# Causal masks of an attention block: from TensorE matmuls to GpSimd selects

## The chip, the cores and the metric

The kernel runs on one core of one Trainium2 chip. The metric is the device time of one execution in microseconds (us); lower is better. The engines are named as in the profile: PE is TensorE (PEld its weight loads), DVE is VectorE, ACT is ScalarE, POOL is GpSimd, SP is SyncE, which here only issues DMAs.

## The reference

The input is x, 4 x 256 x 512 float32 (four batch rows, 256 tokens, width 512). The output is x + attention(xn) * silu(ffn(xn)), with xn the layer norm of x.

```python
qkv = hidden_states @ qkv_w + qkv_b            # 32 heads of 16, rope on q and k
scores = jnp.einsum('bqhd,bkhd->bhqk', q, k) * scale
scores = scores + (1.0 - causal) * MASK_VAL    # MASK_VAL = -66504
probs = jax.nn.softmax(scores, axis=-1)
ctx = jnp.einsum('bhqk,bkhd->bqhd', probs, v).reshape(b, s, e)
return ctx @ out_w + out_b
...
delta = jnp.einsum('te,teo->to', gates, all_deltas)   # top 2 of 4 LoRA experts
x = x + s * _silu(delta)
```

## The kernel before, in words

Everything is one program whose five instruction streams walk the same list of steps, ORDER, and each engine takes from a step what is its own. `plan` (L86) makes the list: each step has a tick written by hand (ATTENTION, ROW, FIRST, SECOND, LAST, L38 to L83), and the list is sorted by tick. Each engine runs its instructions strictly in that order, so a step's place in the list is its place in every engine's queue.

The attention is tiled in units of 4 heads of one batch row (32 units); two units are a pair, so there are 16 pairs, numbered 0 to 15, each at 100 ticks from the last. The steps of one pair:

- `row` (six per pair, L752): scores with queries on the partitions, one PSUM bank of 128 x 512 per step, two banks in turn. Step n with n % 3 == 0 holds four heads x 128 keys (the first 128 queries); the others hold two heads x 256 keys. First a mask matmul (L767, `tri_row` x `mask_id`, the triangle's values for the 128 x 128 diagonal block of each head), then one matmul per head (L771).
- on DVE in the same step, L617: the maximum over keys of each head and query, read from PSUM (L623).
- `msplit` (L625): when all six maxima of a pair are there, DVE splits the negated maxima into three bf16 parts (L632 to L635, one after the other). `mt` (L775): PE transposes them (L779), ACT copies the result to `m_rows` (L480) and issues a DMA that writes it as three more rows into `stack` (L485), so that the next score matmuls subtract the maximum.
- `tt` (six per pair, L782): the scores again, with keys on the partitions: a mask matmul (L796, `tri_col` x `mask_id`) and one matmul per head (L800); the first `tt` of a pair waits for the DMA of `m_rows`. ACT writes the exponentials to `probs` (L497). Two PSUM banks in turn: `tt` n waits for the exponentials of n - 2.
- `pv` (two per pair, L804): probabilities times values, with a column of ones for the sum (16 matmuls, L823), which wait for the exponentials of the unit; `ov`: ACT copies the result (L508).

Around this the list holds the projections (`proj`, three fp32 passes per k at L712 to L714), the rope (DVE L594 and L596, then an addition on POOL, L417), transposes and splits of q and k (`qkt`: PE L749, ACT L454, DVE L611 to L615; `stack`: DMAs by SP), and per batch row the normalisation (`otok`, `ctxt`), the gates, the experts (`delta`) and the output projection (`wo`). These borrow three other PSUM banks in turn. POOL builds the constant masks at the start (L368 to L394).

In the text, the period of pair k is the time from the start of the first `tt` of pair k - 1 to the start of the first `tt` of pair k.

## Time and profile before

| | us |
|---|---|
| median of 3 runs (lowest, highest) | 272.05 (270.95, 274.22) |
| the profiled execution | 271.67 |
| span of its profile, first to last instruction | 269.9 |

The profiled execution's time holds some 1.8 us around the span. Its mean granted TensorE clock is 0.977 of full speed. Busy time of an engine is the union of its instructions; matmuls are pipelined, so the time that one matmul really takes on PE is read from one start to the next.

### The profile page before, as it was taken

How to read it: one execution, taken by the hardware profiler on the slowest of the kernel's cores; microseconds unless marked ns; L12 is line 12 of the kernel's file. 1: busy time of each engine (PE TensorE's matmuls, PEld its weight loads, DVE VectorE, ACT ScalarE, POOL GpSimd, SP SyncE). 2: the span in 40 equal slices, each digit the busy share in tenths (PEclk: the TensorE clock that was granted, in tenths of full speed). 3: DMA queues.
4: the chain of work that ended last, by engine and by line, in shares of the span. 5: the costliest groups of instructions: out<-in, count | busy, mean ns of one | idle time of the engine just before them, and what ended most of it. 6: DMA issues, size and time to landing. Idle time of an engine off the chain costs nothing.

```text
span 269.9 us, 5523 instructions
## 1 busy us (share of the span) xinstructions
PE 242.4 (90%) x1984; PEld 179.6 (67%) x1984; DVE 186.1 (69%) x426; ACT 110.8 (41%) x230; POOL 53.1 (20%) x66
## 2 busy tenths in 40 slices
PE   0698889979968789999999999999999989999993
PEld 0586777757644467778768687687777746766572
DVE  4867975673696974679959666599866578954361
ACT  3522341014643550355544343064736255644720
POOL 7264513613000111320001213110010100010103
PEclk9999799988998999999999999999999999999998
DMA  6992036665105465600332655300515665000001
GB/s 236 326 344 96 5 59 101 104 104 89 23 8 95 74 104 93 102 8 1 65 58 43 132 94 112 59 0 14 87 26 117 103 132 88 4 32 14 39 0 78
DMA packets 15144, 22.03 MB, mean 82 GB/s; under 512 B 4366, under 2 KB 4750, under 8 KB 15118
## 3 DMA queue, kind: packets, MB, share of 16 engines
q1 hardware_dynamic: 14542, 21.49, 37.4%
q8 instruction: 16, 0.26, 0.4%
q10 hardware_dynamic: 576, 0.21, 0.3%
q14 instruction: 10, 0.08, 0.1%
HBM read 6.73 MB, written 2.10 MB: 33 GB/s over the span
## 4 chain that ended last, share of the span: by engine, by line
PE 77%; DVE 8%; POOL 4%; DMA 4%; issue 3%; ACT 3%; POOLq 0%; ACTq 0%; DVEq 0%
PE misc_bank L712 12%; PE misc_bank L713 11%; PE misc_bank L714 11%; PE o_bank L823 8%; PE t_bank L800 7%; PE row_bank L771 6%; PE t_bank L796 5%; PE row_bank L767 5%; DMA stack<-m_rows 4%; PE misc_bank L719 3%; PE misc_bank L832 2%; PE misc_bank L749 1%; PE misc_bank L839 1%; DVE mx L623 1%; PE misc_bank L779 1%
## 5 line engine op out<-in xcount | busy, mean ns | idle before, releaser
L623 DVE TENSOR_REDUCE mx<-row_bank 128x2 f32<-128x512 f32 (+1 forms) x96 | 64.2, 684 | 23.3 <-PE row_bank L771 23.0
L497 ACT ACTIVATE probs<-t_bank 128x512 f32<-128x512 f32 x96 | 55.1, 597 | 32.4 <-PE t_bank L800 29.1
L712 PE MATMUL misc_bank<-w_hi,x_hi 128*128 128x512 f32 (+2 forms) x128 | 49.1, 383 | 1.4 <-DVE x_lo L582 1.0
L713 PE MATMUL misc_bank<-w_lo,x_hi 128*128 128x512 f32 (+2 forms) x128 | 45.6, 356 | 0.0
L714 PE MATMUL misc_bank<-w_hi,x_lo 128*128 128x512 f32 (+2 forms) x128 | 45.4, 355 | 0.0
L800 PE MATMUL t_bank<-stack 99*128 99x256 bf16 (+1 forms) x256 | 37.4, 247 | 0.0
L771 PE MATMUL row_bank<-stack 96*128 96x128 bf16 (+1 forms) x256 | 37.0, 249 | 0.0
L796 PE MATMUL t_bank<-mask_id,tri_col 128*128 128x256 bf16 (+1 forms) x96 | 30.1, 314 | 4.0 <-DMA stack<-m_rows 3.7
L767 PE MATMUL row_bank<-mask_id,tri_row 128*128 128x256 bf16 (+1 forms) x96 | 30.5, 317 | 2.2 <-DVE mx L623 2.2
L424 POOL TENSOR_TENSOR fin<-fin,xs 128x512 f32<-128x512 f32 x8 | 10.2, 1273 | 107.2 <-DVE fin L704 107.2
L417 POOL TENSOR_TENSOR qk_rot<-qk_rot,rope_sin_part 128x512 f32<-128x512 f32 x16 | 20.5, 1281 | 49.1 <-DVE rope_sin_part L596 49.1
L712 PEld LDWEIGHTS misc_bank<-w_hi,x_hi 128*128 128x128 f32 x128 | 25.6, 200 | 4.8 <-issue 1.2
L823 PE MATMUL o_bank<-probs,v_ones 128*17 128x128 f32 (+1 forms) x512 | 27.5, 334 | 0.0
L714 PEld LDWEIGHTS misc_bank<-w_hi,x_lo 128*128 128x128 f32 x128 | 25.2, 197 | 3.0
L508 ACT ACTIVATE o_t<-o_bank 128x256 f32<-128x256 f32 x32 | 12.3, 384 | 35.8 <-PE o_bank L823 35.8
L713 PEld LDWEIGHTS misc_bank<-w_lo,x_hi 128*128 128x128 f32 x128 | 25.4, 198 | 2.3
L800 PEld LDWEIGHTS t_bank<-stack 99*128 99x128 bf16 x256 | 22.6, 98 | 5.4
L771 PEld LDWEIGHTS row_bank<-stack 96*128 96x128 bf16 x256 | 22.7, 99 | 5.1
L594 DVE TENSOR_TENSOR qk_rot<-misc_bank,rope_t 128x512 f32<-128x512 f32 x16 | 11.1, 691 | 19.2 <-PE misc_bank L719 19.0
L823 PEld LDWEIGHTS o_bank<-probs,v_ones 128*17 128x17 f32 x512 | 11.9, 98 | 14.7 <-issue 6.8
L480 ACT ACTIVATE m_rows<-misc_bank 24x256 bf16<-24x256 bf16 x16 | 5.9, 367 | 28.1 <-PE misc_bank L779 28.1
L767 PEld LDWEIGHTS row_bank<-mask_id,tri_row 128*128 128x128 bf16 x96 | 9.3, 96 | 11.7 <-issue 9.4
(108 smaller groups left out, 350.4 us busy)
## 6 DMA issues: line engine op xcount, KB each, us to landing
stack<-parts SPq DMA_DIRECT2D x192, 64.0 KB, 2.4
stack<-in_w_all SPq DMA_DIRECT2D x4, 512.0 KB, 4.4
out<-fin SPq DMA_DIRECT2D x8, 256.0 KB, 2.3
xs<-in_x SPq DMA_DIRECT2D x3, 512.0 KB, 10.5
stack<-in_w_all SPq DMA_DIRECT2D x2, 580.0 KB, 6.8
probs<-in_w_out SPq DMA_DIRECT2D x2, 512.0 KB, 9.4
xs<-in_x SPq DMA_DIRECT2D x2, 256.0 KB, 3.0
ctx_n<-in_experts_b SPq DMA_DIRECT2D x2, 128.0 KB, 9.6
```

The lines of the kernel that those rows point to most:

```text
L417: pool.tensor_tensor(qk_rot[:, t, w, :], qk_rot[:, t, w, :], rope_sin_part[:, r % 2, :], ALU.add).then_inc(rope_done, 1)
L497: nc.scalar.activation(probs[:, n % 6, :], t_bank[n % 2][:, :], ACT.Exp, scale=SCALE).then_inc(exp_done, 1)
L508: nc.scalar.activation(o_t[:, u, :], o_bank[:, 0:S], ACT.Copy).then_inc(o_copied, 1)
L623: dve.tensor_reduce(m[:, t, h0:h1], row_bank[n_ % 2][:, :].rearrange("p (h n) -> p h n", h=h1 - h0), AX.X, ALU.max).then_inc(row_max, 1)
L712: pe.matmul(bank, hi, rhs_hi, start=(k == 0), stop=False)
L713: pe.matmul(bank, hi, rhs_lo, start=False, stop=False)
L714: last = pe.matmul(bank, lo, rhs_hi, start=False, stop=False)
L767: pe.matmul(bank[:, :, t * P:(t + 1) * P], tri_row[:, :], mask_id[:, :].unsqueeze(1).broadcast_to([P, len(heads), P]), start=True, stop=False,
L771: last = pe.matmul(bank[:, j, :], stack[0:96, 0, 4 * u + h, t * P:(t + 1) * P], stack[0:96, 1, 4 * u + h, 0:width], start=False, stop=True ...
L796: pe.matmul(bank[:, :, 0:P], tri_col[:, :], mask_id[:, :].unsqueeze(1).broadcast_to([P, len(heads), P]), start=True, stop=False, skip_grou ...
L800: last = pe.matmul(bank[:, j, :], stack[0:99, 1, 4 * u + h, kb * P:(kb + 1) * P], stack[0:99, 0, 4 * u + h, q0:S], start=False, stop=True, ...
L823: last = pe.matmul(o_bank[32 * h:32 * h + D + 1, kb * P:S], v_ones[:, b % 2, kb, 8 * h + u, :], probs[:, n % 6, at:at + width], start=(kb ...
```

## The change

The mask matmuls L767 and L796 go, with `mask_id`, `tri_row` and `tri_col`. The first matmul of a bank starts its accumulation instead. What is masked is masked later:

- `tt`: POOL clears the masked part of the exponentials in SBUF (an affine select over the 128 x 128 diagonal block of each head: 128 x 256 elements in a step of two heads, 128 x 512 in one of four), and `pv` waits for POOL instead of ACT.
- `row`: three new steps take the place of DVE's read from PSUM. `rcopy`: ACT copies the bank to `scores` in SBUF (three buffers); the PE step `row` n now waits for the copy n - 2, where it waited for the maximum n - 2. `rmask`: POOL selects over the diagonal blocks (128 x 512 elements with four heads, 128 x 256 with two). `rmax`: DVE takes the maximum from SBUF.
- `msplit` moves from tick 63 to 74 and `mt` from 89 to 97; all other ticks stay, and apart from the new steps and these two the sorted list is the same.

```diff
 ATTENTION = {
     ("row", 0): -10, ("row", 1): -4, ("row", 2): 17, ("row", 3): 32, ("row", 4): 40, ("row", 5): 58,
-    ("msplit",): 63, ("mt",): 89, ("tt", 0): 123, ("tt", 1): 134, ("tt", 2): 140, ("tt", 3): 165,
+    ("rcopy", 0): -8, ("rcopy", 1): -1, ("rcopy", 2): 20, ("rcopy", 3): 35, ("rcopy", 4): 44, ("rcopy", 5): 61,
+    ("rmask", 0): -7, ("rmask", 1): 0, ("rmask", 2): 21, ("rmask", 3): 36, ("rmask", 4): 45, ("rmask", 5): 62,
+    ("rmax", 0): 3, ("rmax", 1): 9, ("rmax", 2): 29, ("rmax", 3): 44, ("rmax", 4): 53, ("rmax", 5): 70,
+    ("msplit",): 74, ("mt",): 97, ("tt", 0): 123, ("tt", 1): 134, ("tt", 2): 140, ("tt", 3): 165,
     ("pv", 0): 171, ("ov", 0): 174, ("tt", 4): 174, ("tt", 5): 174, ("pv", 1): 204, ("ov", 1): 206,
 }
...
+        scores = sb("scores", [P, NSC, 512])
...
-            masked(mask_id, MASK_ID, ALU.is_equal, -1, 1).then_inc(masks_ready, 1)
-            masked(tri_row, MASK_TRI, ALU.is_gt, -1, 1).then_inc(masks_ready, 1)
-            masked(tri_col, MASK_TRI, ALU.is_gt, 1, -1).then_inc(masks_ready, 1)
...
+                if kind == "rmask":
+                    n_ = step[1]
+                    heads, t = (4, 0) if n_ % 3 == 0 else (2, 1)
+                    own = scores[:, n_ % NSC, :].rearrange("p (h n) -> p h n", h=heads)[:, :, t * P:(t + 1) * P]
+                    pool.wait_ge(row_copied, n_ + 1)
+                    pool.affine_select(out=own, in_=own, compare_op=ALU.is_ge, fill=MASK / SCALE, base=0,
+                                       pattern=[[0, heads], [-1, P]], channel_multiplier=1).then_inc(row_masked, 1)
+                if kind == "tt":
+                    N = step[1]
+                    heads = 4 if N % 3 == 2 else 2
+                    own = probs[:, N % 6, :].rearrange("p (h n) -> p h n", h=heads)[:, :, 0:P]
+                    pool.wait_ge(exp_done, N + 1)
+                    pool.affine_select(out=own, in_=own, compare_op=ALU.is_ge, fill=0.0, base=0,
+                                       pattern=[[0, heads], [1, P]], channel_multiplier=-1).then_inc(causal_done, 1)
...
+                if kind == "rcopy":
+                    n = step[1]
+                    act.wait_ge(row_full, n + 1)
+                    if n >= NSC:
+                        act.wait_ge(row_max, n - NSC + 1)
+                    nc.scalar.activation(scores[:, n % NSC, :], row_bank[n % 2][:, :], ACT.Copy).then_inc(row_copied, 1)
...
-                if kind == "row":
+                if kind == "rmax":
...
-                    dve.wait_ge(row_full, n_ + 1)
-                    dve.tensor_reduce(m[:, t, h0:h1], row_bank[n_ % 2][:, :].rearrange("p (h n) -> p h n", h=h1 - h0),
+                    dve.wait_ge(row_masked, n_ + 1)
+                    dve.tensor_reduce(m[:, t, h0:h1], scores[:, n_ % NSC, :].rearrange("p (h n) -> p h n", h=h1 - h0),
                                       AX.X, ALU.max).then_inc(row_max, 1)
...
-                        pe.wait_ge(row_max, n - 1)
+                        pe.wait_ge(row_copied, n - 1)
...
-                    pe.matmul(bank[:, :, t * P:(t + 1) * P], tri_row[:, :],
-                              mask_id[:, :].unsqueeze(1).broadcast_to([P, len(heads), P]), start=True, stop=False,
-                              skip_group_check=True)
...
-                                         stack[0:96, 1, 4 * u + h, 0:width], start=False, stop=True,
+                                         stack[0:96, 1, 4 * u + h, 0:width], start=(j == 0), stop=True,
...
-                    pe.matmul(bank[:, :, 0:P], tri_col[:, :],
-                              mask_id[:, :].unsqueeze(1).broadcast_to([P, len(heads), P]), start=True, stop=False,
-                              skip_group_check=True)
...
-                    pe.wait_ge(exp_done, 3 * U + 3)
+                    pe.wait_ge(causal_done, 3 * U + 3)
```

The sorted list in the period of pair 12, before and after (a step's number behind the slash; `row` 75 to 77 are rows 3 to 5 of pair 12, `row` 78 to 80 rows 0 to 2 of pair 13):

```
before: tt/66 row/75 tt/67 otok/2/0/0 tt/68 row/76 row/77 msplit/12 tt/69 pv/22 ov/22 tt/70 tt/71
        mt/12 row/78 row/79 pv/23 ov/23 row/80 tt/72
after:  tt/66 rmax/74 row/75 tt/67 rcopy/75 rmask/75 otok/2/0/0 tt/68 row/76 rcopy/76 rmax/75 rmask/76
        rmax/76 row/77 rcopy/77 rmask/77 tt/69 rmax/77 pv/22 ov/22 tt/70 tt/71 msplit/12 row/78 rcopy/78
        rmask/78 row/79 mt/12 rcopy/79 rmask/79 rmax/78 pv/23 ov/23 rmax/79 row/80 rcopy/80 rmask/80 tt/72
```

The same for pair 6, whose period also holds the output projection of batch row 0 (pairs 10 and 14 are alike); the list after:

```
tt/30 rmax/38 row/39 tt/31 ctxt/0/0/0 rcopy/39 ctxt/0/0/1 rmask/39 delta/0/1 tt/32 row/40 rcopy/40 rmax/39
rmask/40 rmax/40 row/41 rcopy/41 rmask/41 tt/33 wo/0/0/0 rmax/41 pv/10 ov/10 tt/34 tt/35 msplit/6 wo/0/0/1
wo/0/0/2 row/42 wo/0/0/3 rcopy/42 rmask/42 row/43 ctxt/0/1/0 mt/6 rcopy/43 rmask/43 rmax/42 pv/11 ov/11
rmax/43 row/44 rcopy/44 rmask/44 tt/36
```

Before, `mt/6` stood ahead of `row/42 wo/0/0/3 row/43 ctxt/0/1/0`.

## Rows read from the trace of the kernel before

**Rows 1.** The page, part 1: busy us of each engine, share, instructions.

```profile
PE 242.4 (90%) x1984; PEld 179.6 (67%) x1984; DVE 186.1 (69%) x426; ACT 110.8 (41%) x230; POOL 53.1 (20%) x66
```

**Rows 2.** Stages: start:end and length in us, busy us by engine, PEclk, DMA.

```profile
98.00:215.00 117.00, 117.00 (x1006) 88.53 (x1005) 85.20 (x201) 50.93 (x112) 17.02 (x16) 1.00 0.37 66
215.00:250.00 35.00, 33.80 (x341) 22.84 (x343) 25.07 (x73) 19.08 (x41) 1.27 (x1) 1.00 0.26 55
```

**Rows 3.** The page, part 4: the chain that ended last, shares by line.

```profile
PE misc_bank L712 12%; PE misc_bank L713 11%; PE misc_bank L714 11%; PE o_bank L823 8%; PE t_bank L800 7%; PE row_bank L771 6%; PE t_bank L796 5%; PE row_bank L767 5%; DMA stack<-m_rows 4%; PE misc_bank L719 3%; PE misc_bank L832 2%; PE misc_bank L749 1%; PE misc_bank L839 1%; DVE mx L623 1%; PE misc_bank L779 1%
```

**Rows 4.** Groups by line and form: the row masks (count, busy us, mean ns).

```profile
L767 PE MATMUL row_bank<-mask_id,tri_row 128*128 128x256 bf16 x64 | 18.1, 283 | 1.0 <-DVE mx L623 1.0
L767 PE MATMUL row_bank<-mask_id,tri_row 128*128 128x512 bf16 x32 | 12.3, 385 | 1.2 <-DVE mx L623 1.2
```

**Rows 5.** Timeline around the first `tt` of pair 5: start, length in us.

```profile
131.21 0.27 PE L796 MATMUL t_bank<-mask_id,tri_col 128*128 128x256 bf16 x1
131.32 0.38 PE L800 MATMUL t_bank<-stack 99*128 99x256 bf16 x2
131.54 0.38 PE L767 MATMUL row_bank<-mask_id,tri_row 128*128 128x512 bf16 x1
131.74 0.60 ACT L497 ACTIVATE probs<-t_bank 128x512 f32<-128x512 f32 x1
131.76 0.39 PE L771 MATMUL row_bank<-stack 96*128 96x128 bf16 x4
```

**Rows 6.** The chain in order of time: start, us (pair 3; last, one `pv`).

```profile
94.10 0.29 PE misc_bank L779 x2
94.41 0.38 ACT m_rows L480
94.81 2.73 DMA stack<-m_rows
97.59 0.28 PE t_bank L796
...
140.97 0.78 PE o_bank L823 x16
```

**Rows 7.** Timeline, PE: first `tt` of pairs 6, 11, 12, 15.

```profile
142.01 0.27 PE L796 MATMUL t_bank<-mask_id,tri_col 128*128 128x256 bf16 x1
...
213.36 0.27 PE L796 MATMUL t_bank<-mask_id,tri_col 128*128 128x256 bf16 x1
...
221.66 0.28 PE L796 MATMUL t_bank<-mask_id,tri_col 128*128 128x256 bf16 x1 [1.15 <-DMA stack<-m_rows]
...
250.25 0.28 PE L796 MATMUL t_bank<-mask_id,tri_col 128*128 128x256 bf16 x1
```

**Rows 8.** Groups by line and form: prices on ACT and DVE.

```profile
L497 ACT ACTIVATE probs<-t_bank 128x512 f32<-128x512 f32 x96 | 55.1, 597 | 32.4 <-PE t_bank L800 29.1 <-POOL wo_lo L412 2.3
L623 DVE TENSOR_REDUCE mx<-row_bank 128x2 f32<-128x512 f32 x64 | 43.0, 683 | 7.4 <-PE row_bank L771 7.4
L454 ACT ACTIVATE parts<-misc_bank 128x512 bf16<-128x512 f32 x16 | 9.6, 598 | 14.2 <-PE misc_bank L749 14.0
L632 DVE TENSOR_SCALAR m_parts<-mx 128x16 bf16<-128x16 f32 x16 | 4.5, 280 | 0.4
L635 DVE TENSOR_TENSOR m_parts<-m_rest,m_parts 128x16 bf16<-128x16 f32 x16 | 2.8, 175 | 0.5
```

**Rows 9.** Groups by line and form: POOL's select and a 512-element write.

```profile
L387 POOL MEMSET pick_rows<- 128x512 f32 x1 | 0.5, 527 | 0.0
L382 POOL TENSOR_SCALAR_AFFINE_SELECT ident<-ident 128x128 f32<-128x128 f32 x1 | 0.3, 294 | 0.1
```

**Rows 10.** Timeline at the split of pair 0: POOL's rope addition, L632.

```profile
55.80 1.26 POOL L417 TENSOR_TENSOR qk_rot<-qk_rot,rope_sin_part 128x512 f32<-128x512 f32 x1 [2.52 <-DVE rope_sin_part L596]
56.35 0.74 DVE L632 TENSOR_SCALAR m_parts<-mx 128x16 bf16<-128x16 f32 x1
```

**Rows 11.** Waits: waiter, released by: us in total, times, longest.

```profile
PEld o_bank L823 <- ACT probs L497: 1.9, 6, 0.4
```

More of the change, by code:

```diff
@@ L97, in plan @@
             kind, i = name[0], name[1:]
-            if kind in ("row", "tt"):
+            if kind in ("row", "rcopy", "rmask", "rmax", "tt"):
                 step = (kind, 6 * s + i[0])
@@ L140, in bass_attention_times_silu_lora @@
     MID = (H - VCUT) * D
-    MASK_ID = 163.0
-    MASK_TRI = MASK / SCALE / MASK_ID
-    assert NT == 2 and WC == 3 * E + ER + NE and MASK_TRI == -1632.0
+    NSC = 3
+    assert NT == 2 and WC == 3 * E + ER + NE
     ORDER = plan(NB, NU)
@@ L202, in bass_attention_times_silu_lora @@
         ident_b = sb("ident_b", [P, P], BF16)
-        mask_id = sb("mask_id", [P, P], BF16)
-        tri_row = sb("tri_row", [P, P], BF16)
-        tri_col = sb("tri_col", [P, P], BF16)
         ln_st = sb("ln_st", [P, NT, 6])
@@ L271, in bass_attention_times_silu_lora @@
         stack_in = [sem(f"stack_in{u}") for u in range(NU)]
-        row_full, row_max = sem("row_full"), sem("row_max")
+        row_full, row_copied, row_masked = sem("row_full"), sem("row_copied"), sem("row_masked")
+        row_max = sem("row_max")
         mp_ready = sem("mp_ready")
         m_in = [sem("m_in0"), sem("m_in1")]
-        t_full, exp_done = sem("t_full"), sem("exp_done")
+        t_full, exp_done, causal_done = sem("t_full"), sem("exp_done"), sem("causal_done")
         o_full, o_copied = sem("o_full"), sem("o_copied")
@@ L757, in _ @@
                     pe.wait_ge(stack_in[u], 96 * (b + 1))
-                    if n == 0:
-                        pe.wait_ge(masks_ready, 4)
                     if n >= 2:
-                        pe.wait_ge(row_max, n - 1)
+                        pe.wait_ge(row_copied, n - 1)
                     heads = range(4) if i == 0 else range(2 * i - 2, 2 * i)
@@ L777, in _ @@
                     pe.wait_ge(mp_ready, s + 1)
+                    if s == 0:
+                        pe.wait_ge(masks_ready, 1)
                     for t in range(NT):
@@ L795, in _ @@
                     bank = t_bank[n % 2][:, :].rearrange("p (h n) -> p h n", h=len(heads))
-                    pe.matmul(bank[:, :, 0:P], tri_col[:, :],
-                              mask_id[:, :].unsqueeze(1).broadcast_to([P, len(heads), P]), start=True, stop=False,
-                              skip_group_check=True)
                     for j, h in enumerate(heads):
                         last = pe.matmul(bank[:, j, :], stack[0:99, 1, 4 * u + h, kb * P:(kb + 1) * P],
-                                         stack[0:99, 0, 4 * u + h, q0:S], start=False, stop=True,
+                                         stack[0:99, 0, 4 * u + h, q0:S], start=(j == 0), stop=True,
                                          skip_group_check=True)
```

## The prediction

> **What bounds the kernel now.** I read the page's busy line first [rows 1]: PE 90%, the next engine DVE 69%; ACT and POOL have room in total. The stages say where that holds [rows 2]: from 98 to 215 us PE is busy in all of 117 us, DVE in 85, ACT in 51, POOL in 17. The chain agrees [rows 3]: nearly all of its long shares are PE lines, the two mask matmuls among them with 5% each, and only one foreign entry stands high, the DMA of `m_rows` with 4%. So PE's work bounds the middle, and the one place where PE waits in a pattern is the first `tt` of a pair, for that DMA. In order of time [rows 6] this chain is: `mt` 94.10, ACT's copy, the DMA of 2.73 us, `tt` at 97.59, which is 3.49 us from `mt` to `tt`. PE has to fill these 3.49 us from what the list puts between the two steps, or stand.
>
> **What is removed.** A mask matmul occupies PE from its start to the next start: 0.11 us with 256 columns (131.21 to 131.32) and 0.22 with 512 (131.54 to 131.76) [rows 5]; the mean durations of 283 and 385 ns [rows 4] overlap with what follows. Of `row` there are 64 and 32 [rows 4], of `tt` as many by the code: 128 x 0.11 + 64 x 0.22 = 28.2 us of PE, 1.76 per pair. If all of it came off the end, the profiled 271.67 would be 243.5.
>
> **What is added.** ACT: 96 copies of 128 x 512 from PSUM, priced by L454, also a copy from PSUM, at 0.60 [rows 8], 57 us in all; ACT goes from 111 to 168. DVE: the same 96 maxima at 0.68 [rows 8], read from SBUF; not shown, I take the same price (half of it would be the lower end, and nothing much hangs on it). POOL: 192 selects, of 256 elements (128 times) or 512 (64 times). The trace has one select only, of 128 elements in 0.29 [rows 9]. Lower end: 256 for that same 0.29, and 512 for 0.53, what POOL took to write as many [rows 9]. Upper end: in proportion to 0.29, that is 0.59 and 1.18. I take the middle, 0.44 and 0.85, since the row's fixed part isn't known; POOL then gains 128 x 0.44 + 64 x 0.85 = 111 us less some 1.5 of set-up, and stands near 163. In sum all four engines would fit under 243. But the engines work in list order, and there are loops.
>
> **Loop one: from `mt` to `tt`.** The 3.49 us stay. `mt` moves behind two or more PE steps that stood between it and `tt`, and the masks between them go too. For seven pairs (1, 2, 3, 6, 10, 12, 14) the list leaves one `pv` (0.78 [rows 6]) and one `row` (0.22, the two matmuls of 0.11 in [rows 5]): 1.0 us, so PE stands some 2.4 us. Pairs 4, 5, 8, 9 and 13 have one or two small steps more and stand about 1.5 to 1.9; pair 0 some 2.8; pairs 7, 11 and 15 have three quarters to all of an output projection tile there and don't stand. That is about 28 us of waits. Today, by the same count, it is about 8; the row of pair 12 shows one of them, 1.15 us [rows 7]. So some 20 of the 28 us come back here alone.
>
> **Loop two: from `tt` to `mt`.** In a stretch without projections PE soon waits for others. Pair 12, from its list: first `tt` at 0; its exponentials start at 0.42 (0.53 in [rows 5], less the mask). ACT then has exp, exp, copy, exp, copy, copy in that order, 6 x 0.60, done at 4.0. POOL has select, select, select of `row` 75 (0.85, to 3.15), of `tt` 68 (0.85, to 4.0), then `row` 76 and, released by ACT's last copy, `row` 77, to 4.9. DVE's last maximum is done at 5.9 (two in a row, 0.68 each), the split (0.28 and three of 0.175 [rows 8]) at 6.7, `mt` 6.8, and with 3.49 the next `tt` at 10.3. PE itself needs less than 6 of these 10.3 us. Today the period is 221.66 - 213.36 = 8.30 [rows 7], so it loses 2.0. By the lower price of the select it comes to 9.5, by the upper to 11.1.
>
> **The other periods**, each in the same way, against today's:
> - Pairs 13 and 15 have the same loop, 10.3 to 10.4; today 12 to 15 take 28.59 together [rows 7], of which 14 takes about what 6 takes. Loss 1.7 and 1.2.
> - Pair 6: 142.01 - 131.21 = 10.80 [rows 5, 7], all PE, 9.0 without masks. Loop one adds 2.4; `row` 41 waits for the copy of `row` 39, which stands third on ACT, about 1; `pv` 10 waits for the select of `tt` 32 behind ACT's copies and tanh and POOL's selects, about 0.9; some 0.5 of this overlaps. 12.8, so 2.0 lost; the same for 10 and 14: 6.0.
> - Pairs 4, 8, 5, 9 (projections in plenty): 1.8 saved, 1.5 to 1.9 given back in loop one, DVE full in 5 and 9: 0.
> - Pairs 7 and 11: 1.8 saved, 0.3 lost: -1.5 each.
> - Pairs 1 to 3, already bound by DVE and the chain: +0.2 together. Rows wait for ACT's copies instead of DVE's maxima, which gains in 2; the longer path loses in 3.
> - Up to the first `tt`: +0.5. Less set-up on POOL (-0.3) and five or so row masks (-0.6); against it, the last select of pair 0 queues behind the rope addition that runs to 57.06 [rows 10]: 57.06 + 0.44 + 0.68 = 58.2 where the split starts at 56.35 today (+1.8), though the split's first operation then isn't blocked for 0.46 of its 0.74 (below).
> - The tail: `pv` 30 and 31 wait for a four-head select behind the exponentials, which they follow directly today (six such waits of at most 0.4 [rows 11]): 0.85 and a hop, less the masks: +0.9.
>
> Sum: 0.5 + 0.2 + 0 - 3.0 + 6.0 + 4.9 + 0.9 = +9.5. 271.67 + 9.5 = **281 us**; the profiled execution is 0.4 below the median of 272.05, within its spread.
>
> **POOL and DVE side by side.** While POOL's rope addition ran to 57.06, DVE's L632 took 0.74 instead of its mean 0.28, and ended right after it [rows 10, 8]. With POOL three times as busy, the split's operations and those on q and k can be held up by half a select each. I put 0 to 4 us on this and only in the range. The Trainium skill ("SBUF — State Buffer", section "Who interferes with whom") has the rule for it: a DVE operation that uses two ports or two SBUF inputs and a GpSimd operation exclude each other for a whole instruction, while a reduction never contends. The trace agrees, with 0.74 against 0.28. By the rule the maxima are safe, but each of ten tight splits could wait for about 0.4, and the sum would be 285.
>
> **Rivals.**
> 1. Faster: the row path hides. If copies, selects and maxima come early enough for PE never to wait for them, only loop one stays: -28.2 + 20 = -8, and the time is about **262** (264 with the tail). It decides at pair 12: ACT's and POOL's share of the loop would have to end before PE reaches `mt`, at about 5.9 instead of 6.8 us. For it: PE is 100% busy today, so others have slack in most stretches. Against it: six ACT operations of 0.60 in a row are rows, not guesses.
> 2. Nothing new is waited for at all, the change gives what it removes: 243.5. Against it: the list puts `mt` closer to `tt`.
> 3. GpSimd becomes the bound: the upper price of the select costs 0.8 in each of nine tight periods, with 4 for the shared ports: 281 + 7 + 4 = **292**. For it: a select was never seen at this size. Against: POOL's write of 512 took 0.53, so 1.18 is much.
> 4. No change: the lower price (0.8 less in nine periods, 7 us) and no hold-ups: 274, or 272 with a little overlap that I don't see.
>
> **The numbers.** Forecast 0.55, rival 1 0.15, rival 2 0.03, rival 3 0.15, rival 4 0.12. Faster by over 1% (about what a measurement of this kernel can tell): 0.18; within 1%: 0.12; slower: 0.70. The range takes rival 1 with its tail as the lower end and rival 3 as the upper: 264 to 292; the forecast's own range is 275 to 288.
>
> **What would show it.** Right: PE busy about 214; in the waits, `tt` L800 released by the DMA of `m_rows` with some 25 us in twelve or more places; `pv` released by POOL's select; the period of pair 12 near 10.3, of 7 and 11 shorter than today; the median select of a `row` near 0.44 and 0.85. Wrong: a select near 0.3 and 0.5 (then rival 4 or 1); periods of pairs 6, 10 and 14 under 10.8 (loop one absorbed); waits for ACT's copies absent. TensorE's clock, granted at 0.977 in the mean, may dip where PE stands; I count nothing for it.

## The result: 297.9 us, slower by 9.6%

| | us |
|---|---|
| after, median of 4 runs (lowest, highest) | 297.91 (296.39, 299.69) |
| before, beside it | 271.52 (270.95, 274.22) |
| ratio, 95% interval | 1.0961 (1.0903 to 1.1019) |
| span of the profile after (before) | 295.2 (269.9) |
| mean granted clock after (before) | 0.89 (0.977) |

The forecast was 281.0, in 264 to 292: the sign was right, the size was not, and the time lies above the range. The engines' busy time on the page after, to be held against [rows 1], and the granted clock in 40 slices, after and (last line) before:

```profile
PE 236.2 (80%) x1792; PEld 171.8 (58%) x1792; DVE 197.3 (67%) x426; ACT 156.1 (53%) x326; POOL 143.7 (49%) x252
...
PEclk9999599957965559999997999999979977996999
...
PEclk9999799988998999999999999999999999999998
```

All 192 mask matmuls are gone (1984 to 1792), yet PE is busy only 6.2 us less, and its share fell from 90% to 80%. The shares by engine in the chain that ended last, after and then before ([rows 3] has the lines):

```profile
PE 44%; DVE 24%; issue 10%; POOL 9%; ACT 8%; DMA 3%; ACTq 1%; POOLq 1%; DVEq 0%
...
PE 77%; DVE 8%; POOL 4%; DMA 4%; issue 3%; ACT 3%; POOLq 0%; ACTq 0%; DVEq 0%
```

DVE, POOL and ACT now hold 41% of the chain together, where they held 15%: PE alone no longer bounds the kernel, and the chain runs through the other engines as well. What PE waits for, in the view of waits (us in total, times, longest):

```profile
PE t_bank L814 <- DMA stack<-m_rows: 8.5, 8, 1.7
PE t_bank L814 <- ACT scores L505: 7.2, 4, 2.0
PE misc_bank L796 <- issue: 6.1, 1, 6.1
PE o_bank L837 <- POOL probs L431: 5.0, 11, 0.7
PE misc_bank L796 <- DVE m_parts L655: 4.2, 3, 1.6
PE row_bank L786 <- ACT scores L505: 3.6, 4, 1.9
PE misc_bank L796 <- DVE part_rest L631: 3.0, 2, 1.5
...
PEld t_bank L814 <- DMA stack<-m_rows: 19.4, 12, 2.3
```

L814 is `tt` (L796 and L800 before), L796 now `mt`, L837 `pv`, L786 `row`. The new operations, in the groups by line and form (busy us, mean ns, then the idle time before them):

```profile
L505 ACT ACTIVATE scores<-row_bank 128x512 f32<-128x512 f32 x96 | 57.2, 611 | 46.3 <-PE row_bank L786 34.6 <-ACT m_rows L494 6.1 <-DVE mx L643 3.7
L431 POOL TENSOR_SCALAR_AFFINE_SELECT probs<-probs 128x256 f32<-128x256 f32 x64 | 26.8, 422 | 29.0 <-ACT probs L517 28.3
L423 POOL TENSOR_SCALAR_AFFINE_SELECT scores<-scores 128x256 f32<-128x256 f32 x64 | 26.6, 419 | 28.5 <-ACT scores L505 28.0
L643 DVE TENSOR_REDUCE mx<-scores 128x4 f32<-128x512 f32 x32 | 21.8, 680 | 18.7 <-POOL scores L423 18.6
L431 POOL TENSOR_SCALAR_AFFINE_SELECT probs<-probs 128x512 f32<-128x512 f32 x32 | 21.2, 661 | 2.7 <-ACT probs L517 1.8
L423 POOL TENSOR_SCALAR_AFFINE_SELECT scores<-scores 128x512 f32<-128x512 f32 x32 | 20.4, 638 | 12.4 <-ACT scores L505 12.4
```

Copies (0.61) and maxima (0.68) cost what was forecast; the selects 0.42 and about 0.65, under the 0.44 and 0.85 taken. So the prices of the new operations did not make the loss. The idle columns show where it lies: DVE stood 18.6 us ahead of the four-head maxima, and 41.5 ahead of all, for GpSimd's select.

Where the 25.3 us of span came in, by the forecast's own groups of periods (us, profiled executions; e5 and e14 are runs of below with the same PE list, e14 without GpSimd's select on the scores):

| group | before | after | change | forecast | e5 | e14 |
|---|---|---|---|---|---|---|
| up to the first `tt` | 61.4 | 66.7 | +5.3 | +0.5 | 65.3 | 61.2 |
| pairs 1 to 3 | 36.2 | 40.5 | +4.3 | +0.2 | 39.3 | 37.8 |
| 4, 8, 5, 9 | 67.2 | 70.7 | +3.5 | 0 | 71.7 | 70.5 |
| 7, 11 | 27.0 | 28.3 | +1.3 | -3.0 | 35.2 | 26.8 |
| 6, 10, 14 | 32.4 | 36.0 | +3.6 | +6.0 | 33.1 | 31.7 |
| 12, 13, 15 | 26.1 | 32.7 | +6.6 | +4.9 | 33.5 | 31.2 |
| tail | 19.7 | 20.3 | +0.6 | +0.9 | 20.3 | 20.3 |

The six tight pairs (6, 10, 14, 12, 13, 15) came to 10.2 us where 10.9 were forecast, but as 3.6 and 6.6 where 6.0 and 4.9 were: the sum fits better than its parts. The loss that was not foreseen is in the first four lines: 14.4 us where -2.3 were forecast.

The times below are medians of those executions that lie within 1.5% of the fastest of their kernel; the profiled executions of e1, e7 and e14 are 6, 8 and 4 us above these, and their traces are read for places and not for times.

### The profile page after: what moved, and what is told of

Its sections match the earlier page's. It is cut to its first block, busy times and chain, and to the rows that moved or that the text cites. A ratio compares the mean times of both kernels' runs of the same rounds, so it can differ in the third digit from the quotient of the medians.

```text
span 295.2 us, 5609 instructions
## 1 busy us (share of the span) xinstructions
PE 236.2 (80%) x1792; PEld 171.8 (58%) x1792; DVE 197.3 (67%) x426; ACT 156.1 (53%) x326; POOL 143.7 (49%) x252
## 4 chain that ended last, share of the span: by engine, by line
PE 44%; DVE 24%; issue 10%; POOL 9%; ACT 8%; DMA 3%; ACTq 1%; POOLq 1%; DVEq 0%
PE misc_bank L732 10%; PE misc_bank L733 9%; PE misc_bank L734 9%; DVE mx L643 5%; PE o_bank L837 4%; PE t_bank L814 4%; DVE parts L635 3%; PE row_bank L786 3%; DVE part_rest L631 3%; ACT scores L505 3%; ACT probs L517 3%; POOL scores L423 2%; PE misc_bank L739 2%; POOL probs L431 2%; DVE parts L634 2%
## 5 line engine op out<-in xcount | busy, mean ns | idle before, releaser
L643 DVE TENSOR_REDUCE mx<-scores 128x2 f32<-128x512 f32 (+1 forms) x96 | 64.1, 680 | 41.8 <-POOL scores L423 41.5
L505 ACT ACTIVATE scores<-row_bank 128x512 f32<-128x512 f32 x96 | 57.2, 611 | 46.3 <-PE row_bank L786 34.6
L423 POOL TENSOR_SCALAR_AFFINE_SELECT scores<-scores 128x256 f32<-128x256 f32 (+1 forms) x96 | 46.9, 492 | 40.9 <-ACT scores L505 40.3
L431 POOL TENSOR_SCALAR_AFFINE_SELECT probs<-probs 128x256 f32<-128x256 f32 (+1 forms) x96 | 47.8, 502 | 31.7 <-ACT probs L517 30.1
L814 PE MATMUL t_bank<-stack 99*128 99x256 bf16 (+1 forms) x256 | 40.5, 279 | 17.3 <-DMA stack<-m_rows 8.5
L786 PE MATMUL row_bank<-stack 96*128 96x128 bf16 (+1 forms) x256 | 41.3, 274 | 4.0 <-ACT scores L505 3.6
L814 PEld LDWEIGHTS t_bank<-stack 99*128 99x128 bf16 x256 | 20.6, 108 | 30.9 <-DMA stack<-m_rows 19.4
L837 PE MATMUL o_bank<-probs,v_ones 128*17 128x128 f32 (+1 forms) x512 | 31.3, 364 | 5.0 <-POOL probs L431 5.0
L732 PEld LDWEIGHTS misc_bank<-w_hi,x_hi 128*128 128x128 f32 x128 | 26.8, 209 | 5.0 <-issue 1.3
L786 PEld LDWEIGHTS row_bank<-stack 96*128 96x128 bf16 x256 | 19.6, 108 | 16.8 <-issue 15.1
L837 PEld LDWEIGHTS o_bank<-probs,v_ones 128*17 128x17 f32 x512 | 13.9, 103 | 19.5 <-POOL probs L431 9.4
L614 DVE TENSOR_TENSOR qk_rot<-misc_bank,rope_t 128x512 f32<-128x512 f32 x16 | 11.0, 688 | 14.3 <-PE misc_bank L739 14.3
L468 ACT ACTIVATE parts<-misc_bank 128x512 bf16<-128x512 f32 x16 | 9.6, 609 | 12.3 <-PE misc_bank L769 12.1
```

Source lines behind the costliest of these rows:

```text
L423: pool.affine_select(out=own, in_=own, compare_op=ALU.is_ge, fill=MASK / SCALE, base=0, pattern=[[0, heads], [-1, P]], channel_multiplier= ...
L431: pool.affine_select(out=own, in_=own, compare_op=ALU.is_ge, fill=0.0, base=0, pattern=[[0, heads], [1, P]], channel_multiplier=-1).then_i ...
L505: nc.scalar.activation(scores[:, n % NSC, :], row_bank[n % 2][:, :], ACT.Copy).then_inc(row_copied, 1)
L643: dve.tensor_reduce(m[:, t, h0:h1], scores[:, n_ % NSC, :].rearrange("p (h n) -> p h n", h=h1 - h0), AX.X, ALU.max).then_inc(row_max, 1)
L732: pe.matmul(bank, hi, rhs_hi, start=(k == 0), stop=False)
L786: last = pe.matmul(bank[:, j, :], stack[0:96, 0, 4 * u + h, t * P:(t + 1) * P], stack[0:96, 1, 4 * u + h, 0:width], start=(j == 0), stop=True,
```

## Experiments

**The halves.** e1 moves only `msplit` and `mt` in the kernel before. e2 is the kernel before with the `tt` half alone: GpSimd clears the exponentials, rows stay as they were. e3 is the other half: the kernel after with the `tt` mask matmuls back. e4 is the kernel before without any mask (it leaves out the causal mask).

```diff
@@ e1, on the kernel before @@
-    ("msplit",): 63, ("mt",): 89,
+    ("msplit",): 74, ("mt",): 97,
@@ e2, on the kernel before; e3 is the reverse, on the kernel after @@
+                    pool.wait_ge(exp_done, N + 1)
+                    pool.affine_select(out=own, in_=own, compare_op=ALU.is_ge, fill=0.0, base=0,
+                                       pattern=[[0, heads], [1, P]], channel_multiplier=-1).then_inc(causal_done, 1)
...
-                    pe.matmul(bank[:, :, 0:P], tri_col[:, :],
-                              mask_id[:, :].unsqueeze(1).broadcast_to([P, len(heads), P]), start=True, stop=False,
...
-                    pe.wait_ge(exp_done, 3 * U + 3)
+                    pe.wait_ge(causal_done, 3 * U + 3)
@@ e4, on the kernel before @@
-                    pe.matmul(bank[:, :, t * P:(t + 1) * P], tri_row[:, :],
...
-                    pe.matmul(bank[:, :, 0:P], tri_col[:, :],
...
```

> The kernel before with nothing but the two moved ticks (msplit 74, mt 97). Theory A (the loss comes from the list: mt now stands so near the first tt of its pair that TensorE has to wait for the DMA): 275 to 279, and the DMA of m_rows releases the first tt in ten or more pairs. Rival B (the loss comes from the longer row path and the clock, the ticks are harmless): 270 to 273.

> The kernel before, its ticks and its row masks on TensorE, but the masks of tt taken from TensorE and the exponentials cleared by GpSimd. If the half on tt is harmless and the row path carries the loss: 14 us of TensorE go, some come back as waits of pv for the select: 260 to 266. Rival (GpSimd's selects, by their waits and the ports that they share with VectorE, carry the loss): 272 or more.

> The changed kernel with the masks of tt back on TensorE and no selects on the exponentials; the row path and the ticks as changed. If the row path carries the loss: 290 to 302, no faster than the whole change by more than its selects' waits. Rival (the loss is shared out evenly, or is the selects' on the exponentials): 285 or less.

> The kernel before without any mask matmul and with nothing in their place (it leaves the causal mask out, so the attention is not causal); ticks as before. If TensorE's columns are what bounds the kernel before: 28 us go less the waits that come up at mt and the first tt (8 to 12 us): 251 to 257. Rival (the loops of the other engines bind already, or the clock falls when TensorE stands): 262 or more.

Measured (in brackets the ratio to the kernel before, run beside it, and its 95% interval): e1 286.4 (1.0575, 1.0494 to 1.0655), e2 268.5 (0.9915, 0.9872 to 0.9959), e3 295.4 (1.0855, 1.0767 to 1.0942), e4 259.1 (0.9523, 0.945 to 0.9595). So the row half, with its two ticks, makes the loss, and the `tt` half by itself gains 0.8%: e2 is faster than both kernels. Only e3 fell in a range that was set for it: e1 cost more than either of its theories allowed, e2 lies between its two, and so does e4. Taking all masks off with nothing in their place is worth 12.4 us at this list, where the forecast began with 28.2. The page of e4 says why, in its first line:

```profile
PE 218.0 (85%) x1792; PEld 158.7 (62%) x1792; DVE 184.6 (72%) x426; ACT 108.6 (42%) x230; POOL 52.1 (20%) x66
```

PE is busy 24.4 us less than in [rows 1], but the span falls only from 269.9 to 256.1: PE stands 10.6 us more. It waits 6.6 us for the split (3.5 before), 5.5 for the DMA of `m_rows` (3.7), 3.4 for DVE's maxima (2.2) and 2.0 for the exponentials (0.2): these come hardly earlier than before.

In e1 the later `mt` gave, in the view of waits (second line: the same before):

```profile
PE t_bank L796 <- DMA stack<-m_rows: 17.6, 13, 2.1
...
PE t_bank L796 <- DMA stack<-m_rows: 3.7, 4, 1.1
```

The forecast's loop one is right in kind: some 20 us were forecast, 14 more are seen.

**The row path, one member at a time.** e5 moves `mt` in the kernel after back to 89, and `msplit` to 72, just behind the last maximum (70). e7 is the kernel after without GpSimd's select on the scores (it leaves out the mask of the maxima: DVE waits for the copy), e14 the same at e5's ticks. e15 is e2 without row masks (it leaves out the same).

```diff
@@ e5 and e14, on the kernel after @@
-    ("msplit",): 74, ("mt",): 97,
+    ("msplit",): 72, ("mt",): 89,
@@ e7 and e14, on the kernel after @@
-                    pool.affine_select(out=own, in_=own, compare_op=ALU.is_ge, fill=MASK / SCALE, base=0,
-                                       pattern=[[0, heads], [-1, P]], channel_multiplier=1).then_inc(row_masked, 1)
...
-                    dve.wait_ge(row_masked, n_ + 1)
+                    dve.wait_ge(row_copied, n_ + 1)
@@ e15, on e2 @@
-                    pe.matmul(bank[:, :, t * P:(t + 1) * P], tri_row[:, :],
...
```

> The changed kernel with msplit at tick 72 and mt back at 89, where it was before the change. Theory A (the moved mt, through the wait for the DMA and the low clock that follows, is most of the loss; alone it cost 16 us): 280 to 287. Rival B (with the longer row path TensorE now stands at mt for the split instead, and the time only changes its place): 293 to 299.

> The changed kernel without GpSimd's selects on the row scores (it leaves the causal mask out of the maxima): VectorE takes the maximum of ScalarE's copy. If GpSimd's hop (0.42 or 0.64 and its queue) is what makes the loop from tt to mt long: 286 to 292. If ScalarE's copies and the place of mt carry it: 294 to 298.

> The changed kernel without GpSimd's select on the scores, so that the maxima run over masked keys too (it leaves out the mask of the maxima), and with msplit at 72 and mt at 89: TensorE's list is the one that took 300.8 us with the select. Theory (GpSimd's place in the loop of rows, select and hop, costs some 0.8 to 1.4 us per tight period): 284 to 290, and TensorE's waits at mt for the split's parts fall from 20 us to under 12. Rival (ScalarE's copy in its queue is what makes the maxima late, not the select): 296 or more, with the waits at mt still over 16 us.

> The half of the change that wins (GpSimd clears the exponentials, the rows' maxima straight from PSUM as before) with the row masks left out altogether, so that the maxima run over masked keys too (it leaves out the mask of the maxima). It tells what the select behind the exponentials costs by itself: the same with no select either took 259.1. Theory (the select lies beside other work but for pv's waits and the tail): 259 to 262. Rival (the select delays pv and with it the periods by 0.5 us each): 265 to 269, no better than with the row masks on TensorE.

Measured: e5 300.8 (1.1089, 1.1034 to 1.1145), e7 277.8 in its fastest run and 282.9 to 286.0 in the other three, e14 277.4 (1.0224, 1.0126 to 1.0322), e15 266.3 (0.9817, 0.9735 to 0.9899). e5 came out just above its rival's range, e7 and e14 below what their theories allowed. With these times the change can be walked in steps:

| step | time | difference |
|---|---|---|
| before | 271.5 | |
| `tt` masks to GpSimd (e2) | 268.5 | -3.0 |
| row masks off PE, nothing in their place (e15) | 266.3 | -2.2 |
| rows through ScalarE's copy (e14; ticks of e5) | 277.4 | +11.1 |
| GpSimd's select between copy and maximum (e5) | 300.8 | +23.4 |
| `msplit`, `mt` later (after) | 297.9 | -2.9 |

The step of -2.2 is not clear of noise (the intervals of e2 and e15 overlap). The select on the scores is the largest member: 23.4 us at e5's ticks, and at the ticks of the kernel after (e7) 20 by the fastest run and 12 to 15 by the others, so about half to nine tenths of the loss of 26.4. The first lines of the pages of e5 and e14, two runs of nearly the same clock:

```profile
PE 233.3 (78%) x1792; PEld 165.7 (56%) x1792; DVE 194.0 (65%) x426; ACT 155.0 (52%) x326; POOL 143.9 (48%) x252
```

```profile
PE 233.1 (83%) x1792; PEld 168.2 (60%) x1792; DVE 189.6 (68%) x426; ACT 155.2 (56%) x326; POOL 98.9 (35%) x156
```

PE is busy for the same time, at a mean clock of 0.922 and 0.914, but the spans are 298.5 and 279.5: the 19.0 us between them are PE standing. In time on POOL the select is 47 us of 0.42 and 0.64 each; it costs through its place, in the middle of ACT, POOL, DVE, PE. By e3 the load on POOL is not the reason: there, without the selects on the exponentials, POOL is busy 98 us instead of 144, and DVE still waits 43.3 us for the select on the scores (41.5 in the kernel after). The waits show the place, of e5 and then of e14 (`issue` at `mt` is the wait of pair 0):

```profile
DVE mx L643 <- POOL scores L423: 47.0, 39, 4.0
...
PE misc_bank L796 <- DVE m_parts L655: 17.0, 13, 3.5
...
PE misc_bank L796 <- issue: 5.1, 1, 5.1
```

```profile
DVE mx L635 <- ACT scores L497: 18.9, 15, 3.1
...
PE misc_bank L788 <- DVE m_parts L647: 7.3, 6, 1.8
...
PE misc_bank L788 <- issue: 2.0, 1, 2.0
```

Without the select DVE waits 18.9 us for scores instead of 47.0, and PE waits for the split 9.3 us instead of 22.1. In e5 `mt` waits for the split, in the kernel after the first `tt` waits for the DMA: the ticks only choose the place of the wait. That fits the ticks' price: they cost e1 14.9 us and gain 2.9 here.

e15 went by its rival: against e4, which has no select there, the select behind the exponentials costs 7.2 us, so of the 12.4 that the bare removal is worth 5.2 are left.

**Moving the row path or `pv`.** e9 and e10 shift the whole row path of the kernel after by 25 and 40 ticks, e12 that of e2 by 12, e16 moves e2's `pv` by 8.

```diff
@@ e9, on the kernel after; e10 with 40 for 25, e12 with 12, on e2 @@
-    ("row", 0): -10, ("row", 1): -4, ("row", 2): 17, ("row", 3): 32, ("row", 4): 40, ("row", 5): 58,
+    ("row", 0): -35, ("row", 1): -29, ("row", 2): -8, ("row", 3): 7, ("row", 4): 15, ("row", 5): 33,
...
-    ("msplit",): 74, ("mt",): 97,
+    ("msplit",): 49, ("mt",): 72,
@@ e16, on e2 @@
-    ("pv", 0): 171, ("ov", 0): 174, ("tt", 4): 174, ("tt", 5): 174, ("pv", 1): 204, ("ov", 1): 206,
+    ("pv", 0): 179, ("ov", 0): 182, ("tt", 4): 174, ("tt", 5): 174, ("pv", 1): 212, ("ov", 1): 214,
```

> The changed kernel with all steps of the row path (row, rcopy, rmask, rmax, msplit, mt) 25 ticks earlier, against unchanged tt and pv. Theory D (the loss is latency: the path from a row to the first tt that needs its maximum is longer and the list leaves it no room; the engines' sums fit): 262 to 278, and the waits for the DMA of m_rows fall from 28 us to under 10. Rival E (the queues of GpSimd, ScalarE and VectorE, in list order, are too full, wherever the rows stand): 288 or more.

> The same with 40 ticks. Theory D: as the one with 25 or 2 to 6 us faster, since then nothing waits for the DMA; if the rows then stand in the way of the pair before, up to 5 us slower. Rival E: 288 or more.

> The kernel with the masks of tt alone taken from TensorE (268.7), its rows, msplit and mt 12 ticks earlier. Theory D: what it still waits for at the first tt goes, 260 to 266. Rival: the rows' places were right as they were, 267 to 272.

> The half of the change that wins (268.7 us), with pv and ov 8 ticks later, so that TensorE reaches pv after GpSimd's select and not before. Theory (the wait for the select at pv is still on the path): 265 to 268, with TensorE's waits for POOL at pv under half of what they were. Rival (pv then collides with the next pair's first tt and the context's transposes): 269 to 275.

Measured: e9 310.8 (1.145), e10 307.3 (1.1349), e12 281.7 (1.0375, 1.0319 to 1.0432), e16 273.0 (1.0054, 1.0019 to 1.0089). e12 and e16 are slower than their base, e2, and e9 and e10 than the kernel after. e9, e10 and e16 went by their rivals; e12 is slower than either of its theories allowed. In e9 the wait for the DMA is gone, but the copies and selects of later rows now stand ahead of the exponentials on ACT and POOL:

```profile
PE o_bank L837 <- POOL probs L431: 21.6, 16, 3.6
```

That is 5.0 us in the kernel after. In e10 this wait is down to 1.4, and PE stands at `mt` for the split instead:

```profile
PE misc_bank L796 <- DVE m_parts L655: 19.6, 7, 4.8
```

In e12 PE waits 8.4 us at `row` for DVE's maxima (3.5 in e2) and 6.6 at `pv` for POOL (3.4). In e16 PE's wait at `pv` is gone, and its wait at `tt` for the exponentials grew from 1.3 to 6.8. So none of the moves freed the path: each put a wait in another place.

**The first pair.** e8 gives GpSimd's longest operation there, the low parts of the output weights (`wo_lo`, L410), to DVE. e11 gives the PSUM banks their old rotation.

```diff
@@ e8, on the kernel after @@
-                if kind == "weights" and step[2] >= 4:
+                if kind == "weights" and step[2] in (4, 5):
...
-                if kind == "weights" and step[2] < 4:
+                if kind == "weights" and step[2] not in (4, 5):
@@ e11, on the kernel after @@
+    late = ATTENTION[("mt",)]
+    ATTENTION[("mt",)] = 89
+    as_before = plan(NB, NU)
+    ATTENTION[("mt",)] = late
+    for step in as_before:
```

> The changed kernel with the two low parts of w_out taken by VectorE (1.2 us each) instead of GpSimd (2.4 each), one of which held VectorE's split of pair 0 up for 2.17 us ahead of the first tt. If that hold-up is 2 to 3 of the 5.3 us lost before the first tt: first tt at 63 to 65 instead of 66.7, the whole 293 to 296. Rival (the split waits for the rows anyway): first tt at 66 to 67, 297 to 299.

> The changed kernel, but the three borrowed PSUM banks are given out as if mt stood at its old tick, so that mt of pairs 5 and 9 takes the bank of an otok step instead of that of a qkt step, whose reader on VectorE it waits for (1.5 us in each of the two). If the shifted rotation of banks is that loss: 3 us less, 293 to 296, periods of pairs 5 and 9 at 12.8 to 13.4 instead of 14.3. Rival (the wait moves to the DMA or to the split): 297 to 299.

Measured: e8 295.7 (1.0926, 1.0872 to 1.098), its first `tt` 2.7 us earlier than in the kernel after (64.0 against 66.7); the times alone, 2.2 us apart, are not clear of noise. e6, e11 and e13 have the split blocked in the same way and start their first `tt` at 66.1, 65.7 and 65.4, so the block is worth 1.4 to 2.7 us there. e11 300.1 (1.1057, 1.0999 to 1.1114): its periods 5 and 9 grew from 14.3 to 15.1 and 16.3, so the bank rotation is no cause. The timeline of the kernel after at the split of pair 0, POOL, DVE and PE (start, length, in brackets the idle time before):

```profile
58.22 1.26 POOL L415 TENSOR_TENSOR qk_rot<-qk_rot,rope_sin_part 128x512 f32<-128x512 f32 x1 [1.64 <-DVE rope_sin_part L616]
59.44 0.99 POOL L423 TENSOR_SCALAR_AFFINE_SELECT scores<-scores 128x256 f32<-128x256 f32 x2
60.40 2.34 POOL L410 TENSOR_TENSOR wo_lo<-probs,wo_hi 128x1024 fp32r<-128x1024 f32 x1
...
59.87 0.69 DVE L643 TENSOR_REDUCE mx<-scores 128x2 f32<-128x512 f32 x1 [1.15 <-POOL scores L423]
60.59 2.17 DVE L652 TENSOR_SCALAR m_parts<-mx 128x16 bf16<-128x16 f32 x1
...
63.49 0.37 PE L796 MATMUL misc_bank<-ident_b,m_parts 128*24 128x128 bf16 x2 [6.10 <-issue]
```

The last two selects (59.44) queue behind the rope addition, and the split's first operation, 0.28 in [rows 8], takes 2.17 and ends with `wo_lo` at 62.7. PE stands 6.1 us ("issue" hides the releaser; the split ends just before). In e8 the same operation is short:

```profile
59.37 0.18 DVE L652 TENSOR_SCALAR m_parts<-mx 128x16 bf16<-128x16 f32 x1
```

**The clock.** e6 and e13 put extra 512-column matmuls on PE at its waits, to keep the clock up: e6 at 13 pairs' first `tt` and 6 splits, e13 only in pairs 0 to 3, and fewer.

```diff
@@ e13, on the kernel after; e6 has 6 ahead of the first tt of 13 pairs, 4 to 20 ahead of mt in 6 @@
+                    for _ in range({0: 14}.get(s, 0)):
+                        pe.matmul(misc(step)[:, :].rearrange("p (h n) -> p h n", h=4), ident_b[:, :],
+                                  ident_b[:, :].unsqueeze(1).broadcast_to([P, 4, P]), start=True, stop=True,
...
                     pe.wait_ge(mp_ready, s + 1)
...
+                    if n % 6 == 0 and s in (0, 1, 2, 3):
+                        if n >= 2:
+                            pe.wait_ge(exp_done, n - 1)
+                        for _ in range(3):
+                            pe.matmul(t_bank[n % 2][:, :].rearrange("p (h n) -> p h n", h=4), ident_b[:, :],
...
```

> The changed kernel with matmuls of no use where TensorE stands: six of 512 columns ahead of the wait for the DMA in 13 pairs, four (20 in pair 0) ahead of the wait for the split in six pairs. Theory C (the low clock after such waits costs time by itself): mean granted clock 0.95 or more instead of 0.89, and 284 to 293. Rival (the low clock lies beside waits and costs nothing): the clock rises and the time stays at 296 to 301.

> The changed kernel with TensorE kept busy where it stands early on: 14 more matmuls of 512 columns ahead of the wait of mt 0, and 3 ahead of the first tt of pairs 1 to 3; no other wait is touched. In the changed kernel the stretches at a granted clock of 0.5 add up to 65 us, 44 of them before 111 us. Over the executions of one and the same kernel so far, the span falls by 0.25 us for each us less of such stretches. Theory (the low clock costs time by itself, about 13 of the 26 us): these stretches fall to 30 to 45 us in all and the time falls by 5 to 10 us, to 288 to 293. Rival (the low clock only fills waits for others): the stretches fall as much, the waits grow by as much, and the time stays at 296 or more.

Measured: e6 296.7 (1.0946), mean clock 0.963; e13 297.1 (1.0952, 1.0883 to 1.1022), 0.919. The clock rose from 0.89 in both, the time stayed, as their rivals had it. Both add PE work (118 matmuls in e6), so in sum they are no clean test; period 11, in which neither the kernel after nor e6 has an extra matmul, is. Windows of that period, after and then e6 (length; busy PE, PEld, DVE, ACT, POOL; granted clock; DMA):

```profile
216.49:229.95 13.46, 13.46 (x109) 10.69 (x110) 9.86 (x32) 7.80 (x19) 5.87 (x13) 0.87 0.46 88
```

```profile
216.69:229.94 13.25, 12.02 (x109) 9.31 (x110) 10.10 (x32) 7.72 (x19) 5.85 (x13) 1.00 0.45 87
```

The same work at 0.87 and at full speed: PE busy 13.46 and 12.02, the period 13.46 and 13.25. At full speed PE stands 1.2 us, of which 1.1 before `mt` for the split; at the lower clock the same wait is filled. The lower clock was not what set that period. Period 7 is free of extra matmuls too, but compares nothing: the clock is 0.88 after and 0.90 in e6, and e6 takes 16.37 for 14.80, with 2.7 us at `mt` for the split instead of 1.3.

## Why the prediction was wrong, step by step

- **Loop two was right as a chain; that its length fitted in pair 12 is in part luck.** In pair 12, `mt` was forecast 6.8 us after the first `tt`. The timeline after, from that `tt` on:

```profile
229.95 0.38 PE L814 MATMUL t_bank<-stack 99*128 99x256 bf16 x2
...
233.53 0.77 POOL L423 TENSOR_SCALAR_AFFINE_SELECT scores<-scores 128x256 f32<-128x256 f32 x2
...
233.97 1.28 DVE L643 TENSOR_REDUCE mx<-scores 128x2 f32<-128x512 f32 x2 [0.26 <-POOL scores L423]
...
235.29 0.17 DVE L652 TENSOR_SCALAR m_parts<-mx 128x16 bf16<-128x16 f32 x1
...
235.51 1.12 POOL L431 TENSOR_SCALAR_AFFINE_SELECT probs<-probs 128x256 f32<-128x256 f32 x2 [0.85 <-ACT probs L517]
...
236.01 0.65 DVE L655 TENSOR_TENSOR m_parts<-m_rest,m_parts 128x16 bf16<-128x16 f32 x1
...
236.80 0.27 PE L796 MATMUL misc_bank<-ident_b,m_parts 128*24 128x128 bf16 x2 [1.33 <-DVE m_parts L655]
...
239.81 0.39 PE L814 MATMUL t_bank<-stack 99*128 99x256 bf16 x2 [1.72 <-DMA stack<-m_rows]
```

  236.80 - 229.95 = 6.85, but two errors cancel in it. The last maximum ends at 5.3, not 5.9, since the selects are cheaper; from there to `mt` it is 1.5 us, not 0.9, since the split's last operation took 0.65 beside two selects of POOL and ended with them (0.175 in [rows 8]). The next `tt` came 3.0 us behind `mt`, not 3.49, so the period was 9.9, not 10.3. The chain of six ACT operations, POOL, DVE, split and DMA is there as it was written. Pairs 13 and 15, forecast at 10.3 to 10.4, took 11.5 and 11.3, both at a mean clock of 0.70 (pair 12: 1.00).
- **Loop one was right in kind.** The DMA of `m_rows` holds PEld in 12 places, for 19.4 us, and PE in 8, for 8.5 (some 28 were counted, and some 8 for the kernel before, where the view has 3.7). e1 shows the price of the moved ticks alone. But e5 shows that the ticks were no loss of their own in this kernel.
- **The failed step: outside the tight loops the row path was priced at nothing or nearly.** "Up to the first `tt`: +0.5" came to +5.3, "Pairs 1 to 3 ... +0.2" to +4.3, "Pairs 4, 8, 5, 9 ...: 0" to +3.5, "Pairs 7 and 11: 1.8 saved, 0.3 lost" to +1.3 together: in all 16.7 us above the forecast, where the whole is 15.8 above it. In these periods the forecast summed PE's steps and took the copy, select and maximum as covered by the projections. They weren't. Taking the select away at the same PE list (e5 to e14) gives back 15.2 us in these four groups, 8.4 of them in pairs 7 and 11, which e5's ticks had made longer, and 3.8 in the six tight pairs. By e7, at the ticks of the kernel after, it is 10.4, 6.0 of them ahead of the first `tt`, and 0.7. Pair 8 came out as forecast; pairs 5 and 9 lost 1.1 each, with 1.5 us of PE at `mt` behind DVE's `part_rest` in each (the line of 3.0 us above). In pairs 1 to 3, at clocks of 0.90, 0.55 and 0.50 (0.95, 0.85 and 1.00 before), how much of the 4.3 is the clock stays open.
- **In pair 0** the queue behind the rope addition was foreseen (+1.8). That `wo_lo` would follow the late selects and block the split's first operation was not: the forecast read one blocked split in the rows before and counted it as a gain, since it would move away. It moved under a longer operation. e8 shows 1.4 to 2.7 us of it; e14 and e7, without the select, start their first `tt` at 61.2 and 60.7, within a us of before.
- **In pairs 7 and 11** the removed columns were taken as gain because PE had work between `mt` and `tt`. That holds: PE doesn't wait there for the DMA. It now waits at `mt`, for the split: 1.3 us in pair 7, and 1.1 in pair 11 of e6. The saved columns became a wait or a slower clock, as period 11 of e6 shows; e4's two periods, with no mask and no new path, are 2.5 us shorter than before.
- **The start of the sum, 28.2 us of removed columns.** PE's busy time falls by 24.4 in e4, the time by 12.4. Most of the rest is waits that the masks had covered.
52 x 0.25 is 13 us, an estimate, and a correlation doesn't tell which of the two moves the other. Against it: e6 and e13 raise the clock and gain 1 us, and e5 and e14, with about as much of such time (47 and 48 us), are 19.0 us of span apart. I hold the low clock for mostly a consequence of PE standing, but no run here shows that by itself: how much of the 26 us it adds, between nothing and 13, stays open.
- **POOL and DVE side by side** (0 to 4 us in the range): it did come, and not in pair 0 alone. The split's first operation has a mean of 0.40 after, 0.28 before, and the rise is that of pair 0. Its last operation has doubled, from 175 ns in [rows 8]:

```profile
L655 DVE TENSOR_TENSOR m_parts<-m_rest,m_parts 128x16 bf16<-128x16 f32 x16 | 5.7, 356 | 0.5
```

  The four operations of all splits take 18.5 us after and 12.9 before. In pairs 6, 10, 12 and 14 a split takes 1.37 from its start to its end where it took 0.8; in 13 and 15 it still takes 0.8. The maxima stay at 0.68. So the 0.4 per tight split that the prediction named was about right in four of these six pairs, and it stood in the range and not in the sum; how much of the 5.6 us reached the time, no run isolates. The rule of the Trainium skill ("SBUF — State Buffer", section "Who interferes with whom") agrees with the rows of pair 0 above, where 2.17 and 2.34 end together. The blocked splits do not explain the price of the select: the splits take 16.4 us in e5 and 15.7 in e14.
- **The rivals.** Rival 1 (the row path hides; its sum, 271.67 - 28.2 + 20, is 263.5 and not 262) and 2 fall with the waits for POOL, and rival 4 with the time. Rival 3 (a dear select) came nearest in time, for another reason: the select is cheaper than forecast and still the largest cost.
- **The signs named ahead.** PE was to be busy about 214 us and is 236.2: at the lower clock the same matmuls take longer (13.46 and 12.02 in the windows of period 11 above). Pairs 7 and 11 were to be shorter than 13.5 and took 14.8 and 13.5. `pv` is released by POOL and pair 12 came near 10.3, as named; the selects came to 0.42 and 0.64, the first as named.

## What to carry to other kernels

An engine's share of busy time doesn't say whether a hop through it is free. Where several engines take turns on one small result, price the whole chain, each hop with its queue, in every period, also where the bounding engine seems to have enough work; and first measure the removal with nothing in its place, since at the same list that is what the removal can give (here 12.4 us, not 28.2). Of a change with two halves, run each alone: the half with one hop behind an operation that already ended in SBUF gained 3.0 us, the half that added two hops ahead of a maximum lost 24.

Earlier ticks for the late chain were no cure here, where its engines also serve another chain: all three moves of this kind (e9, e10, e12) were slower.

## What the runs showed of the hardware

- GpSimd's affine select takes 0.29 us for 128 elements per partition [rows 9], 0.42 for 256 and 0.64 to 0.66 for 512: about 0.9 ns per element on a fixed part of some 0.18. The dearer end of the forecast (proportional) was far off.
- A DVE operation of 0.18 us took 2.17 beside a GpSimd tensor operation of 2.34, and ended with it. Without that meeting (e8) the first `tt` starts 1.4 to 2.7 us earlier. Another of 0.175 took 0.65 beside two selects.
- The granted clock fell to 0.5, the lower of its two levels, for stretches of up to 27 us (from 83.4 us on), through pairs in which PE stood 3 to 4 us per period. Windows of pairs 2 and 3 after:

```profile
82.14:94.38 12.24, 8.44 (x66) 4.00 (x67) 8.41 (x18) 7.51 (x15) 5.97 (x13) 0.55 0.40 66
94.38:107.17 12.79, 9.33 (x68) 4.90 (x69) 10.07 (x33) 7.54 (x16) 7.33 (x17) 0.50 0.43 69
```

  In e13 the same two periods ran at 0.72 and 0.79 and took 12.26 and 12.27: a clock higher by two fifths, with three extra matmuls in each period, gave 0.5 us of 25. Before, the same two ran at 0.85 and 1.00 and took 11.73 and 9.79.
